# Loading, folding and splitting the weights of two graph-attention layers a stage earlier

## The chip, the cores and the metric

The kernel runs on one core of a Trainium2 chip. The metric is the device time of one execution in microseconds (us); a kernel's time is the median of its runs.

## The reference

A block over 10000 nodes with 512 features: layer norm, then the sum of the input, a two-layer graph attention network and a linear-attention mixer; then a second layer norm and a mixture of eight small experts, added on top. What matters here is the graph attention (heads H = 4, C = 256):

```python
def gat_conv(x, src, dst, W, a_src, a_dst, bias):
    h = (x @ W).reshape(n, H, C)
    al_s = jnp.einsum('nhc,hc->nh', h, a_src)
    al_d = jnp.einsum('nhc,hc->nh', h, a_dst)
    e = jax.nn.leaky_relu(al_s[src] + al_d[dst], 0.2)
    w = jnp.exp(e - segment_max(e, dst)[dst])
    alpha = w / segment_sum(w, dst)[dst]
    out = segment_sum(h[src] * alpha[:, :, None], dst)
    return out.reshape(n, H * C) + bias
h = relu(gat_conv(xn, src, dst, W1, a_src1, a_dst1, b1))   # W1: 512 x 1024
h = relu(gat_conv(h, src, dst, W2, a_src2, a_dst2, b2))    # W2: 1024 x 1024
gnn = h @ Wfc + bfc                                        # Wfc: 1024 x 512
```

## The kernel before

The kernel is written engine by engine. Every stage is a block with one instruction stream per engine; the streams meet in semaphores, and at the end of a stage its semaphores are cleared behind a barrier of all engines. The order of instructions in each stream is fixed by hand. SyncE (SP), ScalarE (ACT) and GpSimd (POOL) issue the DMAs.

The stages follow each other:

- `edges` (L140) sorts the 12500 edges into items of 64 slots, each item belonging to one of 79 tiles of 128 nodes, and loads the first weights.
- `dense_in` has two parts. `weights_in` (L369) prepares W1 and the mixer's weights. `tiles_in` (L470) then goes over the 79 tiles, 39 trips of two and one more: statistics, normalised rows, their transpose, the product with W1 and the keys and values of the mixer. Every fp32 product is made of three, with the operands split in a high part (rounded to the fp32r type) and a low part. GpSimd scatters the edges' slots into a table in device memory in the first half of these tiles.
- `gat` runs twice. First `gat_weights` (L805) prepares the weight that follows the layer: W2 behind layer 1, Wfc behind layer 2. For layer 1 it also turns the slot table into source and destination numbers (L873 to L883), and folds W2 with the attention vectors: for each of eight row chunks k, GpSimd multiplies by a_src (L862) and VectorE by a_dst (L889), and VectorE sums each product by head (L890, L892), which gives eight more columns of the weight, the logit columns. ScalarE makes the high part (L847); GpSimd and VectorE take turns at the low part (L850). Layer 2 has no fold, only the split. Then `gat_items` (L919) goes over the items in a loop of two: gather the edges' rows (POOL, L1049), softmax weights (VectorE and ScalarE), sum by destination, and, for each finished state, its transpose (L1315), bias and ReLU (ScalarE L1120), the split (ScalarE L1127, VectorE L1198, POOL L1062), and the product with the next weight (TensorE L1321).
- `tail` adds the mixer and the experts.

A row of the node table, and of the weight with its logit columns, has 1040 columns: two halves of 512 features, 4 source logits and 4 destination logits each; the last 4 columns carry the softmax denominator.

In a tile of `tiles_in`, VectorE's order is: statistics of the next tile (`stats`, L632 to L643), den columns (L654), `sums` (L675, L676), `low` (L648, needs ScalarE's L579, which needs TensorE's transposes L731), the key features (L660, L663, L666), the low parts of rows and keys (L680, L670). ScalarE's order: square roots (L568), x_norm (L572), the eviction of h (L592), L579, the exponential (L597), ReLU (L598) and two high parts (L601, L603). TensorE's: product with W1 and with the key weights (both L739), the next tile's transposes (L731, which wait for x_norm and for L592), keys times rows (L749).

Before the loop of `gat_items` the first two items are worked off out of the loop; each engine's stream has its own opening. VectorE's is `prepare`, `softmax_exponents`, `softmax_weights` and `combine` for items 0 and 1, in an order that interleaves them.

Of the kernel before, what the change touches and what calls it, by code (L numbers as in the profile page):

```python
# [12 lines left out]
P = 128  # L13
# [93 lines left out]
def build(nc, x, src, dst, W1, as1, ad1, b1, W2, as2, ad2, b2, Wfc, bfc, qkv_w, qkv_b, out_w, out_b,  # L107
# [10 lines left out]
    with keep:  # L118
# [18 lines left out]
        with ExitStack() as st:  # L137
            wq = st.enter_context(nc.sbuf_tensor("wq", [P, 2, KD, D], f32r))
            with ExitStack() as first:
                sem = semaphores(nc, first)  # L140
                pre = dict(w1=first.enter_context(nc.sbuf_tensor("w1_stage", [P, KD, ROW], f32)),
                           qkv=first.enter_context(nc.sbuf_tensor("qkv_stage", [P, 12, D], f32)),
                           att=first.enter_context(nc.sbuf_tensor("att_rep", [P, 2, HC], f32)),
                           loaded=sem("weights_loaded"), src=dict(w1=W1, qkv=qkv_w, att=(as1, ad1)))
                edges(nc, K, pre, src, dst, dram)
                dense_in(nc, K, pre, wq, x, qkv_b, gamma, beta, bfc, out_b, dram)
            gat(nc, K, 1, b1, W2, as2, ad2, dram["h1t"], dram["h2t"], dram)
            gat(nc, K, 2, b2, Wfc, None, None, dram["h2t"], dram["yt"], dram)
            tail(nc, K, wq, out_w, Wr, br, fW1, fb1, fW2, fb2, out, dram)
# [204 lines left out]
def dense_in(nc, K, pre, wq, x, qkv_b, gamma, beta, bfc, out_b, dram):  # L354


    with ExitStack() as st:
        def sb(name, shape, dt=f32):
            return st.enter_context(nc.sbuf_tensor(name, shape, dt))

        w1 = sb("w1", [P, 2, KD, ROW], f32r)
        wkv = sb("wkv", [P, 2, KD, 2 * D], f32r)
        bkv = sb("bkv", [P, 2 * D])
        with ExitStack() as prep:
            weights_in(nc, K, pre, prep, w1, wkv, bkv, wq, qkv_b, gamma, beta)
        tiles_in(nc, K, st, w1, wkv, bkv, x, bfc, out_b, dram)
# [103 lines left out]
def tiles_in(nc, K, st, w1, wkv, bkv, x, bfc, out_b, dram):  # L470
    def sb(name, shape, dt=f32):
# [5 lines left out]
    xb = sb("x_rows", [P, 2, D])  # L477
# [4 lines left out]
    xn = sb("x_norm", [P, D])  # L482
    xt = sb("x_norm_t", [P, 2, 2, D], f32r)
    ho = sb("h_rows", [P, 2, ROW])
    ke = sb("k_exp", [P, D])
    kf = sb("k_feat", [P, D])
    kp = sb("k_feat_parts", [P, 2, D], f32r)
    xp = sb("x_norm_parts", [P, 2, 2, D], f32r)
    ksum = sb("k_feat_sums", [P, D])
    one = sb("one_column", [P, 1])  # L490
    sx = sb("x_sum", [P, 2, D])
    bias = sb("last_biases", [P, 2, D])
    gt = sb("x_by_k", [P, KD, D])
# [12 lines left out]
             "a_dve bn_seen slot_free slot_copied sum_ready").split()  # L506
# [9 lines left out]
    def _(e):  # L516
# [7 lines left out]
        with e.Fori(0, TRIPS - 1) as t:  # L524
            it = e.snap(t)
            for p in range(2):
# [3 lines left out]
                keep_sum(i, p)  # L530
        e.wait_ge(S["sum_ready"], NT - 2)
# [95 lines left out]
    def _(e):  # L627
# [22 lines left out]
        def body(i, it, p, ahead=True):  # L650
# [50 lines left out]
        with e.Fori(0, TRIPS) as t:  # L701
            it = e.snap(t)
            c.base, c.n = e.snap(it * A_STEPS + A_START), 0
# [3 lines left out]
        c.base, c.n = 0, A_STEPS * TRIPS + A_START  # L707
# [84 lines left out]
def gat(nc, K, layer, bias, W, att_s, att_d, table, result, dram):  # L792

    WO = ROW if layer == 1 else D
    with ExitStack() as st:
        w = st.enter_context(nc.sbuf_tensor(f"w_next{layer}", [P, 2, KH, WO], f32r))
        bcol = st.enter_context(nc.sbuf_tensor(f"bias_c{layer}", [P, KH], f32))
        with ExitStack() as prep:  # L800
            gat_weights(nc, K, prep, layer, w, bcol, bias, W, att_s, att_d, dram)
        gat_items(nc, K, st, layer, w, bcol, table, result, dram["xst"])


def gat_weights(nc, K, st, layer, w, bcol, bias, W, att_s, att_d, dram):  # L805
    def sb(name, shape, dt=f32):
        return st.enter_context(nc.sbuf_tensor(f"{name}{layer}", shape, dt))

    sem = semaphores(nc, st, str(layer))

    WO = ROW if layer == 1 else D
    ws = sb("w_stage", [P, KH, WO])
    arep = sb("att_rep", [P, 2, HC])
    tmp = sb("att_prod", [P, 2, 2, HC])
    raw = sb("slots_raw", [IG, 4, SLOTS], i32)
    si, di = sb("slots_src_i", [IG, 4, SLOTS], i32), sb("slots_dst_i", [IG, 4, SLOTS], i32)
    sf = sb("slots_f", [IG, 2, 4, 2, SLOTS])
    ps = [st.enter_context(nc.psum_tensor(f"ps_slots{layer}{i}", [2 * SLOTS, NITEMS], f32)) for i in range(2)]
    s_in, a_in, b_in, parts, turned, w_hi, pool_prod, folded, pool_lo, dv = (sem(n) for n in (
        "slots_loaded", "att_loaded", "bias_loaded", "slots_parts", "slots_turned", "gw_hi", "gw_products", "gw_folded",  # L820
        "gw_lo_pool", "gw_dve"))
    w_in = [sem(f"gw_loaded{k}_") for k in range(KH)]
    block = st.enter_context(nc.Block())


    def product_part(row):
        return halves(row) if layer == 1 else row

    def plain(row):
        return paired(row) if layer == 1 else row  # L830

    @block.sync
    def _(e):
        if layer == 1:
            e.dma_start(raw[:, :, :], dram["slots"].ap().rearrange("(g i s) o -> i g (s o)", i=IG, s=SLOTS)).then_inc(s_in, 16)
            for j, a in enumerate((att_s, att_d)):
                e.dma_start(arep[:, j, :], a.rearrange("(o h) c -> o (h c)", o=1).to_broadcast([P, HC])).then_inc(a_in, 16)
        for k in range(KH):
            e.dma_start(product_part(ws[:, k, :]), plain(W[k * P:(k + 1) * P, :])).then_inc(w_in[k], 16)
        e.dma_start(bcol[:, :], bias.rearrange("(k p) -> p k", p=P), allow_slow_non_contiguous=True).then_inc(b_in, 16)  # L840
        e.wait_ge(b_in, 16)

    @block.scalar
    def _(e):
        for k in range(KH):
            e.wait_ge(w_in[k], 16)
            e.activation(product_part(w[:, 0, k, :]), product_part(ws[:, k, :]), ACT.Copy).then_inc(w_hi, 1)  # L847

    def low(e, k):
        return e.tensor_tensor(product_part(w[:, 1, k, :]), product_part(ws[:, k, :]), product_part(w[:, 0, k, :]).bitcast(f32),  # L850
                               ALU.subtract)

    @block.gpsimd
    def _(e):
        if layer == 1:
            e.wait_ge(a_in, 32)
        for k in range(KH):
            if layer == 1:
                e.wait_ge(w_in[k], 16)
                if k >= 2:  # L860
                    e.wait_ge(folded, k - 1)
                e.tensor_tensor(paired(tmp[:, 0, k % 2, :]), halves(ws[:, k, :]), paired(arep[:, 0, :]), ALU.mult).then_inc(pool_prod, 1)  # L862
            if k % 2 == 0:
                e.wait_ge(w_hi, k + 1)
                low(e, k).then_inc(pool_lo, 1)
        e.wait_ge(pool_lo, KH // 2)

    @block.vector
    def _(e):
        c = Chain(e, dv)  # L870
        if layer == 1:
# [12 lines left out]
            e.wait_ge(a_in, 32)  # L884
        for k in range(KH):
            if layer == 1:
# [1206 lines left out]
```

## Time and profile before

| What | us |
|---|---|
| median of 3 runs | 4026.35 |
| lowest, highest run | 4025.38, 4028.09 |
| the profiled execution's own time | 4027.59 |
| its span, first to last instruction | 4026.0 |
| TensorE busy (PE) | 3717.7 (92%) |
| VectorE busy (DVE) | 2511.0 (62%) |
| ScalarE busy (ACT) | 2019.1 (50%) |
| GpSimd busy (POOL) | 997.3 (25%) |
| mean granted TensorE clock | 0.972 |

The profile shows one execution. PE is the matmul row of TensorE and PEld its weight loads, which overlap the matmuls; a busy TensorE is not one at its peak. The clock is the share of full speed that was granted. SPq, ACTq and POOLq are DMAs issued on these engines' queues. An instruction's row gives its start, its duration and, in brackets, the idle time of the engine before it with what ended it. Where a row merges several instructions (x8), it gives the time from the first to the last.

### The profile page before, as it was taken

The numbers are of one execution on the slowest core, as the hardware profiler recorded it, in microseconds if no ns is written. First come the engines' busy times: TensorE is split into PE (matmuls) and PEld (weight loads), VectorE is DVE, ScalarE is ACT, GpSimd is POOL, SyncE is SP. The second block draws the span as 40 slices with busy tenths as digits, with TensorE's granted clock in tenths as the row PEclk, the third lists the DMA queues.
The fourth block names the chain that finished last, engine by engine and source line by source line (L and its number), as shares of the span: only waits on it lengthen the run. The fifth ranks groups of instructions, "written<-read, shape, count | busy, mean of one in ns | idle before, by whom it ended". The sixth has DMA issues, their size and how long they took to land. (4 is left out here: it accounts for less than half of the span.)

```text
span 4026.0 us, 78544 instructions
## 1 busy us (share of the span) xinstructions
PE 3717.7 (92%) x20988; PEld 3127.7 (78%) x20988; DVE 2511.0 (62%) x7699; ACT 2019.1 (50%) x5055; POOL 997.3 (25%) x1370
## 2 busy tenths in 40 slices
PE   3699999999929999999999969999996899999997
PEld 1599999999829999999999946666664677777775
DVE  9666666666575555555555567777775566666665
ACT  0466666666524454444544446666663343443442
POOL 0333331000042222222222233333332122222221
PEclk9999999999959999999999979999998999999998
DMA  1234343333222222222222234444444323323320
GB/s 64 63 137 134 134 141 131 136 131 136 108 80 83 87 86 88 83 83 89 84 89 84 77 121 132 133 132 131 132 135 118 102 89 101 104 89 99 104 83 35
DMA packets 236893, 419.86 MB, mean 104 GB/s; under 512 B 34730, under 2 KB 116778, under 8 KB 236858
## 3 DMA queue, kind: packets, MB, share of 16 engines
q1 hardware_dynamic: 190138, 293.91, 23.0%
q10 hardware_dynamic: 24896, 84.03, 5.3%
q0 software_dynamic: 21824, 41.50, 3.5%
q8 instruction: 15, 0.25, 0.0%
q14 instruction: 20, 0.16, 0.0%
HBM read 254.25 MB, written 188.37 MB: 110 GB/s over the span
## 5 line engine op out<-in xcount | busy, mean ns | idle before, releaser
L1321 PE MATMUL ps_h<-w_next,features_t_parts 128*128 128x346 f32 (+2 forms) x7680 | 1545.7, 347 | 0.0
L1321 PEld LDWEIGHTS ps_h<-w_next,features_t_parts 128*128 128x128 f32 x7680 | 1238.2, 189 | 109.7 <-issue 53.0
L1120 ACT ACTIVATE features_t<-ps_t,bias_c 128x128 f32<-128x128 f32 x1296 | 370.6, 369 | 279.5 <-PE ps_t L1315 272.8
L739 PE MATMUL ps_h<-w,x_norm_t 128*128 128x346 f32 x2844 | 466.5, 321 | 1.6 <-DVE x_norm_t L648 1.6
L1062 POOL TENSOR_TENSOR features_t_parts<-features_t,features_t_parts 128x512 fp32r<-128x512 f32 x160 | 204.1, 1276 | 1052.0 <-ACT features_t_parts L1127 1052.0
L739 PEld LDWEIGHTS ps_h<-w,x_norm_t 128*128 128x128 f32 x2844 | 458.1, 189 | 8.4 <-issue 1.9
L1106 ACT ACTIVATE weights_steep<-ps_b,exponent_shifts 128x64 f32<-128x64 f32 x656 | 215.7, 329 | 490.3 <-DVE exponents L1218 490.3
L1205 DVE TENSOR_REDUCE edge_max<-ps_b 128x4 f32<-128x256 f32 x164 | 68.8, 420 | 398.1 <-PE ps_b L1291 398.1
L1243 DVE SCALAR_TENSOR_TENSOR state<-state,base_scale,ps_a 128x256 f32<-128x256 f32 x648 | 266.9, 472 | 1.9 <-PE ps_a L1307 1.9
L1927 PE MATMUL ps_rot<-g_xn_t,wq 128*128 128x512 f32 x960 | 244.9, 405 | 14.9 <-DMA g_xn_t<-x_norm_t_parts 14.9
L1962 PE MATMUL ps_rot<-mix_out_w,g_q_parts 128*128 128x512 f32 x960 | 243.3, 402 | 1.7
L749 PE MATMUL ps_g<-k_feat_parts,x_norm_parts 128*128 128x512 f32 x960 | 240.9, 399 | 1.4 <-DVE k_feat_parts L670 1.4
L1315 PE MATMUL ps_t<-ident,state 128*128 128x128 f32 x1296 | 204.7, 281 | 32.1 <-DVE state L1243 29.5
L739 PE MATMUL ps_k<-wkv,x_norm_t 128*128 128x512 f32 x948 | 233.4, 395 | 0.0
L1049 POOL DMA_INDIRECT edge_rows<-h_table,edge_index x166 | 180.4, 1087 | 197.5 <-issue 156.0
L1927 PEld LDWEIGHTS ps_rot<-g_xn_t,wq 128*128 128x128 f32 x960 | 179.1, 191 | 58.2 <-issue 13.4
L1315 PEld LDWEIGHTS ps_t<-ident,state 128*128 128x128 f32 x1296 | 149.5, 141 | 91.8 <-issue 61.5
L1107 ACT ACTIVATE weights_flat<-ps_b,exponent_shifts 128x64 f32<-128x64 f32 x656 | 218.8, 333 | 0.0
L1962 PEld LDWEIGHTS ps_rot<-mix_out_w,g_q_parts 128*128 128x128 f32 x960 | 174.3, 188 | 51.1 <-DVE g_z L1789 14.1
L1127 ACT ACTIVATE features_t_parts<-features_t 128x512 fp32r<-128x512 f32 x322 | 205.1, 637 | 5.1
L739 PEld LDWEIGHTS ps_k<-wkv,x_norm_t 128*128 128x128 f32 x948 | 176.3, 188 | 34.4
L749 PEld LDWEIGHTS ps_g<-k_feat_parts,x_norm_parts 128*128 128x128 f32 x960 | 174.3, 188 | 36.3 <-DVE k_feat_parts L670 1.9
(353 smaller groups left out, 5893.6 us busy)
## 6 DMA issues: line engine op xcount, KB each, us to landing
state<-h_table SPq DMA_DIRECT2D x166, 520.0 KB, 3.5
h_table<-next_rows SPq DMA_DIRECT2D x80, 520.0 KB, 2.7
h_table<-h_rows ACTq DMA_DIRECT2D x79, 520.0 KB
g_xn_t<-x_norm_t_parts SPq DMA_DIRECT2D x80, 512.0 KB, 6.1
x_norm_t_parts<-x_norm_t ACTq DMA_DIRECT2D x79, 512.0 KB, 3.5
x_sum_rows<-x_sums SPq DMA_DIRECT2D x82, 256.0 KB
gnn_out<-next_rows SPq DMA_DIRECT2D x80, 256.0 KB, 2.1
x_sums<-x_sum SPq DMA_DIRECT2D x79, 256.0 KB, 3.0
```

The costliest lines, as they stand in the source:

```text
L739: last = e.matmul(o, xt[:, p, a, k * P:(k + 1) * P], w[:, b, k, c0:c1], start=(k == 0 and n == 0), stop=(k == KD - 1 and n == 2))
L749: last = e.matmul(psg[k][:, :], xp[0:rows, p, a, k * P:(k + 1) * P], kp[0:rows, b, :], start=False, stop=(final and m == 2))
L1062: e.tensor_tensor(ft[:, p, 1, D:HC], ff[:, 1, :], ft[:, p, 0, D:HC].bitcast(f32), ALU.subtract).then_inc(S["second_ready"], 1)
L1106: e.activation(steep[:, h, :], psb[:, cols], ACT.Exp, bias=shift[:, h:h + 1])
L1107: last = e.activation(flat_e[:, h, :], psb[:, cols], ACT.Exp, bias=shift[:, HEADS + h:HEADS + h + 1], scale=0.2)
L1120: last = e.activation(ff[:, j, b * P:(b + 1) * P], pst[:, b * P:(b + 1) * P], ACT.Relu, bias=bcol[:, 4 * j + b:4 * j + b + 1])
L1127: e.activation(ft[:, p, 0, j * D:(j + 1) * D], ff[:, j, :], ACT.Copy).then_inc(S[("first_hi", "second_hi")[j]], 1)
L1243: last = e.scalar_tensor_tensor(state[:, 2 + p, head_at(h):head_at(h) + C], flat[:, bass.ds(o + head_at(h), C)], cs[:, h:h + 1], a, ALU.mu ...
L1315: last = e.transpose(pst[:, b * P:(b + 1) * P], state[:, 2 + p, chunk_at(k):chunk_at(k) + P], K["ident"][:, :])
L1321: last = e.matmul(out, ft[:, p, a, k * P:(k + 1) * P], w[:, b, k, c0:c1], start=(k == 0 and n == 0), stop=(k == KH - 1 and n == 2))
L1927: last = e.matmul(bank("q", j)[:, :], wq[:, w, k, j * P:(j + 1) * P], xt[:, m, k, :], start=(k == 0 and n == 0), stop=(k == KD - 1 and n = ...
L1962: last = e.matmul(bank("o", j)[:, :], qp[:, m, k, j * P:(j + 1) * P], T["mw"][:, w, k, :], start=(k == 0 and n == 0), stop=(k == KD - 1 an ...
```

## The change

- W2 goes to SBUF during the first tiles of `tiles_in`: one chunk of 128 rows per trip for eight trips, issued by SP, into a tile `w_raw1` that stays until the layers end. Its space served as the stage for W1 before. The tiles of `tiles_in` now share the space of the stage for the mixer's weights.
- The fold of W2 moves into `tiles_in`, to VectorE alone: in the first 16 trips, one multiplication of 512 columns and one sum by head per tile, between `sums` and `low`; eight trips for a_src, eight for a_dst. VectorE's loop is split into three.
- The slot numbers get a block of their own, `slots_in`, between `tiles_in` and layer 1. `gat_weights` is gone.
- In the opening of `gat_items` ScalarE makes the eight high parts and VectorE the eight low parts, all columns at once, placed between the steps of items 0 and 1. TensorE waits for all eight before its loop.
- Wfc is loaded by one DMA of 2 MB, which ScalarE issues at the start of layer 1's items. The bias columns are loaded by SP in the opening, behind the first two state loads.

```diff
 def build(...)
+                raw1 = layers.enter_context(nc.sbuf_tensor("w_raw1", [P, KH, ROW], f32))
...
+                raw2 = layers.enter_context(nc.sbuf_tensor("w_raw2", [P, KH, D], f32))
+                slots_in(nc, K, dram)
+                gat(nc, K, 1, b1, raw1, (raw2, Wfc), dram["h1t"], dram["h2t"], dram)
+                gat(nc, K, 2, b2, raw2, None, dram["h2t"], dram["yt"], dram)
...
 def tiles_in(...): SP
+        def load_weights(k):
+            e.dma_start(w_flat[:, bass.ds(k * ROW, ROW)].rearrange("p (a b) -> p a b", a=2)[:, :, 0:2 * C],
+                        W[bass.ds(k * P, P), :].rearrange("p (a b) -> p a b", a=2)).then_inc(S["w_in"], 16)
...
+        for j, a in enumerate((att_s, att_d)):
+            e.dma_start(att[:, j, :], a.rearrange("(o h) c -> o (h c)", o=1).to_broadcast([P, HC])).then_inc(S["att_in"], 16)
+        load_weights(0)
+        with e.Fori(0, KH - 1) as t:
+            it = e.snap(t)
+            body(it)
+            e.wait_ge(S["w_in"], it * 16 + 16)
+            load_weights(it + 1)
+        with e.Fori(KH - 1, TRIPS - 1) as t:
+            body(e.snap(t))
+        e.wait_ge(S["w_in"], 16 * KH)
...
 def tiles_in(...): VectorE
+        def fold(k, p, j):
+            if p == 0:
+                e.wait_ge(S["w_in"], k * 16 + 16)
+            c.link(e.tensor_tensor(prod[:, :], w_flat[:, bass.ds(k * ROW + p * HALF, 2 * C)], att[:, j, p * 2 * C:(p + 1) * 2 * C], ALU.mult))
+            c.link(e.reduce_sum(w_flat[:, bass.ds(k * ROW + (ALS, ALD)[j] + 2 * p, 2)], prod[:, :].rearrange("p (h c) -> p h c", h=2), axis=AX.X))
...
                 sums(i + 1, it if p == 0 else it + 1, 1 - p)
+                if folded:
+                    fold(folded[0], p, folded[1])
                 low(i + 1, 1 - p)
...
+        e.wait_ge(S["att_in"], 32)
+        for j in range(2):
+            with e.Fori(0, KH) as t:
+                k = e.snap(t)
...
+                for p in range(2):
+                    body(e.snap(it * 2 + p), it, p, folded=(k, j))
...
+        with e.Fori(2 * KH, TRIPS) as t:
...
 def gat_items(...): SP
         load(0, 0)
         load(1, 1)
+        e.dma_start(bcol[:, :], bias.rearrange("(k p) -> p k", p=P), allow_slow_non_contiguous=True).then_inc(S["b_in"], 16)
...
 def gat_items(...): ScalarE
+        if first:
+            e.dma_start(coming[0][:, :, :], coming[1].rearrange("(k p) n -> p k n", p=P)).then_inc(S["coming_in"], 16)
+            e.wait_ge(S["w_whole"], 1)
+        for k in range(KH):
+            e.activation(wh[:, k, 0:WC], raw[:, k, 0:WC], ACT.Copy).then_inc(S["w_hi"], 1)
         exps(0)
         alphas(0)
         exps(1)
+        e.wait_ge(S["b_in"], 16)
         features(0, 0)
...
 def gat_items(...): VectorE
+        if first:
+            e.tensor_copy(raw[:, :, ALS2:DEN], raw[:, :, ALS:ALD]).then_inc(S["w_whole"], 1)
...
+        def weights_low(*ks):
+            for k in ks:
+                e.wait_ge(S["w_hi"], k + 1)
+                e.tensor_tensor(wl[:, k, 0:WC], raw[:, k, 0:WC], wh[:, k, 0:WC].bitcast(f32), ALU.subtract).then_inc(S["w_lo"], 1)
+
+        weights_low(0, 1)
         prepare(0, 0, 0)
         base = [base_of(e, i) for i in range(2)]
         softmax_exponents(0, 0, 0, base[0])
+        weights_low(2, 3)
         softmax_weights(0, 0, base[0])
         prepare(1, 0, 1)
+        weights_low(4)
         softmax_exponents(1, 0, 1, base[1])
         combine(0, 0, base[0])
+        weights_low(5)
         softmax_weights(1, 1, base[1])
+        weights_low(6, 7)
...
 def gat_items(...): TensorE
         turn(0, 0, 1)
+        e.wait_ge(S["w_lo"], KH)
```

## Rows read from the trace of the kernel before

**Rows 1.** Busy time by stretch (from:to, length, engines' busy us, clock, DMA share, GB/s).

```profile
200.00:1090.00 890.00, 890.00 (x4861) 807.32 (x4860) 546.00 (x1357) 586.52 (x909) 155.95 (x273) 1.00 0.38 134
...
1097.00:1193.00 96.00, 19.46 (x102) 16.90 (x101) 64.56 (x101) 14.30 (x32) 41.37 (x25) 0.54 0.23 76
...
1113.00:1117.00 4.00, 3.69 (x16) 3.49 (x16) 0.17 (x2) 0.00 (x0) 0.00 (x0) 0.50 0.99 377
...
1170.50:1176.50 6.00, 0.00 (x0) 0.00 (x0) 0.79 (x4) 0.00 (x0) 3.10 (x5) 0.50 0.73 220
```

**Rows 2.** Instructions in order of time (start, us, what, idle before), weight block.

```profile
1117.22 0.44 DVE L883 COPY slot_dst<-ps_slots 128x280 f32<-128x280 f32 x1
...
1144.28 3.39 DVE L889 TENSOR_TENSOR att_prod<-w_stage,att_rep 128x1024 f32<-128x1024 f32 x1
...
1165.85 1.22 DVE L850 TENSOR_TENSOR w_next<-w_stage,w_next 128x1024 fp32r<-128x1024 f32 x1
...
1167.71 0.33 DVE L905 TENSOR_TENSOR w_next<-w_stage,w_next 128x64 fp32r<-128x64 f32 x2
...
1169.87 0.23 DVE L1164 TENSOR_TENSOR ident_twice<-ident 128x64 f32<-128x64 f32 x1 [1.83 <-DVEq L1161]
```

**Rows 3.** The same view, the opening of layer 1's items.

```profile
1176.47 0.17 DVE L1189 CAST edge_logit_high<-edge_rows 128x4 fp32r<-128x4 f32 x1 [5.21 <-DMA edge_rows<-h_table,edge_index]
...
1180.38 0.31 ACT L1106 ACTIVATE weights_steep<-ps_b,exponent_shifts 128x64 f32<-128x64 f32 x1 [52.74 <-DVE exponents L1218]
...
1182.25 0.42 DVE L1225 TENSOR_TENSOR weights<-weights_steep,weights_flat 128x256 f32<-128x256 f32 x1 [1.91 <-ACT weights L1109]
...
1185.99 0.42 DVE L1205 TENSOR_REDUCE edge_max<-ps_b 128x4 f32<-128x256 f32 x1 [0.89 <-PE ps_b L1291]
...
1192.82 0.69 DVE L1198 TENSOR_TENSOR features_t_parts<-features_t,features_t_parts 128x512 fp32r<-128x512 f32 x1 [1.14 <-ACT features_t_parts L1127]
...
1193.76 1.21 PE L1321 MATMUL ps_h<-w_next,features_t_parts 128*128 128x346 f32 x3
```

**Rows 4.** Groups of instructions by line (count, busy us, mean ns, idle), 1000 to 1350 us.

```profile
L847 ACT ACTIVATE w_next<-w_stage 128x1024 fp32r<-128x1024 f32 x8 | 8.5, 1057 | 22.9 <-DMA w_stage<-in_L_gnn_W_dram 22.9
...
L890 DVE TENSOR_REDUCE w_stage<-att_prod 128x4 f32<-128x1024 f32 x8 | 9.8, 1220 | 0.3
```

**Rows 5.** Instructions in order of time, between layers 1 and 2.

```profile
2318.78 3.67 SPq L839 DMA_DIRECT2D w_stage<-in_L_gnn_Wfc_dram  x8
...
2324.61 3.32 ACT L847 ACTIVATE w_next<-w_stage 128x512 fp32r<-128x512 f32 x5 [0.86 <-DMA w_stage<-in_L_gnn_Wfc_dram]
...
2330.53 0.96 POOL L1065 MEMSET edge_rows<- 128x1040 f32 x1 [1.64 <-POOLq L91]
...
2354.18 0.69 DVE L1198 TENSOR_TENSOR features_t_parts<-features_t,features_t_parts 128x512 fp32r<-128x512 f32 x1 [1.14 <-ACT features_t_parts L1127]
```

**Rows 6.** Instructions in order of time, two tiles of the dense stage.

```profile
301.71 0.69 DVE L676 TENSOR_TENSOR x_sum<-x_sum,last_biases 128x512 f32<-128x512 f32 x1
...
303.92 0.69 DVE L648 TENSOR_TENSOR x_norm_t<-ps_h,x_norm_t 128x512 fp32r<-128x512 f32 x1 [1.51 <-ACT x_norm_t L579]
...
304.52 0.69 DVE L660 TENSOR_TENSOR ps_k<-ps_k,bkv 128x512 f32<-128x512 f32 x1
...
308.55 0.48 POOL L548 COPY slot_of<-pos 125x1 int32 x1 [1.50 <-DMA slot_table<-slot_of]
...
311.43 2.67 PEld L739 LDWEIGHTS ps_k<-wkv,x_norm_t 128*128 128x128 f32 x12
...
311.53 0.16 DVE L643 SCALAR_TENSOR_TENSOR stat<-mean_var,stat 128x1 f32 x1
...
312.70 1.41 ACT L592 ACTIVATE h_rows<-ps_h,stat 128x346 f32<-128x346 f32 x3
...
314.22 0.52 PEld L731 LDWEIGHTS ps_h<-ident,x_norm 128*128 128x128 f32 x4
...
315.65 0.69 DVE L648 TENSOR_TENSOR x_norm_t<-ps_h,x_norm_t 128x512 fp32r<-128x512 f32 x1 [1.34 <-ACT x_norm_t L579]
```

More of the change, by code:

```diff
@@ L476, in tiles_in @@
     ps = lambda name, w=D: st.enter_context(nc.psum_tensor(name, [P, w], f32))
-    xb = sb("x_rows", [P, 2, D])
+    rest = stage[:, :, :].rearrange("p a d -> p (a d)")
+    xb = rest[:, 0:2 * D].rearrange("p (b d) -> p b d", b=2)
+    sx = rest[:, 2 * D:4 * D].rearrange("p (b d) -> p b d", b=2)
+    gt = rest[:, 4 * D:8 * D].rearrange("p (k d) -> p k d", k=KD)
+    xn, ke, kf, ksum = (rest[:, (8 + j) * D:(9 + j) * D] for j in range(4))
+    att = sb("next_att_rep", [P, 2, HC])
+    prod = sb("next_att_prod", [P, D])
     bn = sb("bn", [P, 6])
@@ L805, in gat_weights @@
[L805 to L834, printed above, removed]
-            e.dma_start(raw[:, :, :], dram["slots"].ap().rearrange("(g i s) o -> i g (s o)", i=IG, s=SLOTS)).then_inc(s_in, 16)
[L836 to L871, printed above, removed]
@@ new lines, in gat, with slots_in, sb, _ @@
+        gat_items(nc, K, st, layer, raw, wh, wl, bcol, bias, coming, table, result, dram["xst"])
+def slots_in(nc, K, dram):
+    with ExitStack() as st:
+        def sb(name, shape, dt=f32):
+            return st.enter_context(nc.sbuf_tensor(name, shape, dt))
+        sem = semaphores(nc, st)
+        raw = sb("slots_raw", [IG, 4, SLOTS], i32)
+        si, di = sb("slots_src_i", [IG, 4, SLOTS], i32), sb("slots_dst_i", [IG, 4, SLOTS], i32)
+        sf = sb("slots_f", [IG, 2, 4, 2, SLOTS])
+        ps = [st.enter_context(nc.psum_tensor(f"ps_slots{i}", [2 * SLOTS, NITEMS], f32)) for i in range(2)]
+        s_in, parts, turned, dv = (sem(n) for n in ("slots_loaded", "slots_parts", "slots_turned", "slots_dve"))
+        block = st.enter_context(nc.Block())
+        @block.sync
+        def _(e):
+            e.dma_start(raw[:, :, :], dram["slots"].ap().rearrange("(g i s) o -> i g (s o)", i=IG, s=SLOTS)).then_inc(s_in, 16)
+        @block.vector
+        def _(e):
+            c = Chain(e, dv)
@@ L916, in _, with gat_items @@
             last.then_inc(turned, 1)
-def gat_items(nc, K, st, layer, w, bcol, table, result, sums):
+def gat_items(nc, K, st, layer, raw, wh, wl, bcol, bias, coming, table, result, sums):
     def sb(name, shape, dt=f32):
@@ L929, in gat_items @@
     OW = ROW if first else D
+    WC = DEN if first else D
     SH = HEADS * SLOTS
@@ L1320, in product @@
                 for n, (a, b) in enumerate(((0, 0), (0, 1), (1, 0))):
-                    last = e.matmul(out, ft[:, p, a, k * P:(k + 1) * P], w[:, b, k, c0:c1],
+                    last = e.matmul(out, ft[:, p, a, k * P:(k + 1) * P], (wh, wl)[b][:, k, c0:c1],
                                     start=(k == 0 and n == 0), stop=(k == KH - 1 and n == 2))
```

87 lines of the change are left out of this document (31 added, 56 removed).

## The prediction

> **What bounds the kernel now.** I read the busy times by stretch first, because the engine shares of the whole span are averages over stages with different limits. Between 200 and 1090 us, in the tiles of the dense stage, TensorE is busy for the whole 890 us at full granted clock, with VectorE at 546 us; between 1097 and 1193 us TensorE works for 19.46 of 96 us and VectorE for 64.56, at a mean clock of 0.54 [rows 1]. So the kernel is bound by TensorE almost everywhere, except in holes where a stage prepares its weights. The largest is the one at 1097 to 1193 us, the smaller one lies between the two attention layers. The second view, the instructions of the holes in order of time, shows what fills them; the third, the same view of two dense tiles, shows how much room the work has that moves there. The chain of waits names lines of the last stage only and tells nothing of these places.
>
> **Boundary before layer 1.** The reader is to see in [rows 2] that VectorE finishes the slot numbers (line 883) at 1117.22 + 0.44 = 1117.66 us, then works on products, reductions and splits of the weights until the last split (line 905) ends at 1168.04, and that the items' block of layer 1 starts 1.83 us later, at 1169.87. The change leaves the slot numbers in a block of their own and takes the rest out. With the same handover the items start at 1117.66 + 1.83 = 1119.49: **-50.4 us**. The added copy of the logit columns, VectorE's first there, is of a kind with the 0.33 us row and runs in the 6.6 us for which VectorE waits on the first gather.
>
> The opening of the items now carries the split: eight ScalarE copies, then eight VectorE subtractions of 1036 columns, and an issue of 2 MB of the other weight on ScalarE's queue ahead of them.
> - ScalarE. A copy of 1024 columns took 1.06 us [rows 4], so eight take at most 8.5 us. With the wait for VectorE's copy and one issue (0.46 us each by the eight of line 839 [rows 5]) they end 9.3 us after VectorE's start; queued behind are the first exponentials, which come at 1180.38 - 1169.87 = 10.5 us [rows 3]. Cost 0; if the issue took over 1.2 us longer than that, the excess would show.
> - VectorE. One subtraction alone took 1.22 us (line 850 [rows 2]); back to back I take 1.14, since the end of one overlaps the next by 0.08 us, as line 660 starts 0.09 before line 648 ends [rows 6]. Numbers 0 and 1 fall into the wait for the gather. Numbers 2 and 3 (2.37) fall into an idle stretch of 1.91: +0.46. Number 4 fits into 0.89 but for 0.26, and a later wait for TensorE takes that up. Number 5 (+1.14) and numbers 6 and 7 (+2.28) stand ahead of line 1198, which before waited 1.14 us for ScalarE. Line 1198 releases the first product at 1193.76 [rows 3], and TensorE's new wait for all eight ends no later. Sum 0.46 + 1.14 + 2.28 - 1.14 = **+2.7 us**. Bounds: 0 if all fits, 9.8 if all eight show.
> - The gather. The first edge rows landed at 1176.47, while the core moved 220 GB/s from 1170.5 to 1176.5 us [rows 1, 3]. The 2 MB would take 5.6 us alone at the 377 GB/s of the weight loads [rows 1]. As a third queue beside two they should slow a gather, not stop it. The row has no such mix: bounds 0 (the holes between 220 and 377 GB/s take it) and 5.6 (all of it goes ahead). I take **+1.5**, nearer the first end, since the core had room. The bias load now sits behind two state loads on SP and is awaited by ScalarE ahead of line 1120, over 20 us after its issue: 0.
>
> Boundary 1 is -50.4 + 2.7 + 1.5 = -46.2 us.
>
> **Boundary before layer 2.** Here the whole weight block goes. Its first load was issued at 2318.78, and the items of layer 2 began with POOL's memset at 2330.53 [rows 5]. The items now begin where that block began: **-11.8 us**. The subtractions have 512 columns: 0.69 us for one (line 676), 0.61 back to back [rows 6]. The first five lie in the same idle stretches as above; three, 1.83 us, stand ahead of line 1198, which waits 1.14 us here too [rows 5]: **+0.7**. ScalarE's copies (five in 3.32 us [rows 5]) are done before the exponentials. The weight itself was loaded a layer earlier, so ScalarE's wait at the end of layer 1 costs nothing. Boundary 2: -11.1 us.
>
> **The dense tiles.** In 32 of 79 tiles VectorE gets one multiply of 512 columns and one reduction of 512 to 2, between line 676 and line 648. SP gets one more issue per pair of tiles (0.46 us) and a wait for the load of a pair ago; queued behind is the load of x rows, which waits for VectorE anyway: 0. VectorE's wait for the attention vectors stands ahead of the loop, with all its tiles queued behind; 1 MB at 377 GB/s takes 2.8 us and lies beside the first tile's statistics: 0, at most those 2.8 us once. The dense stage moves 134 GB/s [rows 1], which leaves the weight loads room.
>
> The room: after line 676 ends, VectorE idles 1.51 us in one tile of a pair and 1.34 in the other, waiting for ScalarE [rows 6]. The fold: multiply 0.61 behind line 676, a wait for it 0.03, a register address 0.1, the reduction, the wait 0.04. The reduction of 1024 to 4 took 1.22 [rows 4], so 512 take about 0.68, near line 676's 0.69. Sum 1.46 us: it fits into 1.51 and is over 1.34 by 0.12. What is late next if it runs over: line 648, with it the bias add, line 597's exponential, the key features, the next tile's statistics (line 643, 311.53), x_norm and line 592 (312.70), which ends at 314.11; TensorE turns the next tile at 314.22, when its previous weight load had ended at 314.10 [rows 6]. So that loop through VectorE and ScalarE is as long as TensorE's, within about 0.1 us, and an overrun is paid in every tile although VectorE is only 61% busy. I take 0.12 in 16 tiles: **+2 us**. Bounds: 0 (it fits; a gain is excluded, since only work is added) and 41 us, if the multiply takes half of the 3.39 us that line 889 took beside POOL [rows 2] and the reduction and addresses 1.0: 2.7 - 1.43 = 1.27 in 32 tiles.
>
> On that upper end. In this trace a two-input instruction of 1024 columns took 3.39 us with POOL on the same kind of work and 1.22 without [rows 2], and POOL does run its scatter in these tiles; but there POOL's copy is the one that stretches (0.48 us at 308.55), and VectorE's two-input lines stay at 0.69 [rows 6]. The Trainium skill, GPSIMD Engine Reference, section 1 (Specifications), says that GpSimd's SBUF interfaces are shared with VectorE and that an instruction with two SBUF inputs contends; the multiply is one. By that rule it would be slow in all 32 tiles (4002, rival 3), by the dense rows not (3971).
>
> **Sum.** The profiled execution took 4027.59 us: 4027.6 - 46.2 - 11.1 + 2 = 3972.3. The median of the runs is 4026.35, 1.2 lower: **3971 us**.
>
> **The rivals.**
> 1. The fold overruns in every tile by 0.2 to 0.6 us (register addresses dearer than 0.1, the reduction near 1 us): 32 x 0.35 = 11 us instead of 2, 3980, up to 3988. For it: the room is 1.34 and my sum 1.46, with nothing to spare. Against: half the columns of a 1.22 us row should not take 1 us [rows 4].
> 2. The opening is slower: the split shows in full (9.8 instead of 2.7) or the 2 MB go ahead of the gather (5.6 instead of 1.5). 3975 to 3982, say 3979. For it: the issue of the 2 MB is ScalarE's first work there, ahead of the gather. Against: 1.91, 0.89 and 1.14 us of idle time [rows 3], which the 9.8 leave out.
> 3. The multiply contends with POOL throughout: 1.70 + 0.77 = 2.47 us, 1.04 over the mean room, 33 us in 32 tiles instead of 2: 4002.
> 4. Slower than before: the fold as a brake of the dense loop. It decides once the overrun eats both boundaries, 57.3 / 32 = 1.79 us per tile, that is a fold of 3.2 us: the multiply at 1.70, the reduction at the 1.22 of the wide one, and 0.3 of waits and addresses. At 3.6 us the time is 4038. Against it: everything in [rows 6] with 512 columns takes 0.69.
> 5. Better than the sum: everything fits in the dense tiles and the gather comes as before, 3967 or a little less.
>
> **How the numbers follow.** Chances: the forecast (3966 to 3977) 0.62, rival 1 0.18, rival 2 0.10, rival 3 0.04, rival 4 0.02, rival 5 0.04. The range 3963 to 3988 takes in rivals 1, 2 and 5 and leaves out 3 and 4 and the ends of the others. A change of 0.2%, 8 us, is about what a measurement of this kernel tells from none. Faster by more than that: all but rival 4 and a little, 0.97; within it 0.01; slower 0.02.
>
> **What would show it.** In the changed kernel's profile: layer 1's first product about 30 us after the slot numbers' end (1193.76 - 1117.66 - 46.2), not 76; POOL's memset as layer 2's first instruction, with no weight load before it; line 648 in the folded tiles still waiting for ScalarE, with the period of a pair at 23.4 to 23.6 us (now two times 11.73, 303.92 to 315.65). A pair at 24 us or more makes rival 1 or 3 right. A first gather more than 8 us after the items' start makes rival 2 right. The prediction is wrong if the two holes don't shrink by some 46 and 11 us, or if the pairs of tiles with a fold are over 0.3 us longer than those without.

## The result and the profile after

The changed kernel takes 3971.62 us (median of 4 runs, 3970.79 to 3972.01), the kernel before 4026.44 in the runs beside it (4025.38 to 4028.09): ratio 0.9865, 95% interval 0.9849 to 0.9880. The forecast was 3971. The profiled execution took 3970.79 us, its span 3969.1, and it is read here in the order of the prediction's steps. The lines of the file have moved: before's 676 is 709 now, 648 is 672, 883 is 877, 1198 is 1183.

First the instructions in order of time (start, duration, what, and in brackets the idle time ahead and what ended it), from the slot numbers' end to layer 1's first product; they answer to [rows 2, 3].

```profile
1116.33 0.44 DVE L877 COPY slot_dst<-ps_slots 128x280 f32<-128x280 f32 x1
1117.72 1.04 DVE L1143 COPY w_raw<-w_raw 128x32 f32<-128x32 f32 x1 [0.95 <-PEq L91]
1117.76 0.96 POOL L1038 MEMSET edge_rows<- 128x1040 f32 x1 [471.50 <-POOLq L91]
1118.04 0.40 ACTq L1104 DMA_DIRECT2D w_raw<-in_L_gnn_Wfc_dram  x1
1118.79 7.76 ACT L1107 ACTIVATE w_high<-w_raw 128x1036 fp32r<-128x1036 f32 x8 [22.97 <-DVE w_raw L1143]
...
1119.85 1.08 POOL L1022 DMA_INDIRECT edge_rows<-h_table,edge_index  x1 [0.88 <-POOL edge_index L1018]
...
1126.58 0.17 DVE L1174 CAST edge_logit_high<-edge_rows 128x4 fp32r<-128x4 f32 x1 [4.31 <-DMA edge_rows<-h_table,edge_index]
...
1130.38 2.38 DVE L1235 TENSOR_TENSOR w_low<-w_raw,w_high 128x1036 fp32r<-128x1036 f32 x2
1130.49 0.31 ACT L1079 ACTIVATE weights_steep<-ps_b,exponent_shifts 128x64 f32<-128x64 f32 x1 [3.95 <-DVE exponents L1203]
...
1143.17 2.38 DVE L1235 TENSOR_TENSOR w_low<-w_raw,w_high 128x1036 fp32r<-128x1036 f32 x2
1145.46 0.68 DVE L1183 TENSOR_TENSOR features_t_parts<-features_t,features_t_parts 128x512 fp32r<-128x512 f32 x1
...
1146.78 0.66 PE L1293 MATMUL ps_p<-ident,alpha 128*128 128x128 f32 x2 [2.94 <-issue]
...
1147.09 0.64 PE L1316 MATMUL ps_h<-w_high,features_t_parts 128*128 128x346 f32 x1
```

The weight block is gone: the items begin 0.95 us behind the slot numbers (1116.77). From the slot numbers' end to layer 1's first product (line 1316) it is 30.32 us now and was 76.10 [rows 2, 3], so **-45.8**. Inside the opening the reader is to see three things. ScalarE's eight copies hide (it idles 3.95 us again before the exponentials). The gather lands 6.73 us after its issue. And TensorE starts its loop (line 1293) only 1.23 us after the last low part (1143.17 + 2.38), with "issue" and not VectorE named as what it waited for.

The same view between the layers, answering to [rows 5].

```profile
2268.07 0.36 SPq L1004 DMA_DIRECT2D h_table<-next_rows  x1
...
2271.90 0.96 POOL L1038 MEMSET edge_rows<- 128x1040 f32 x1 [12.26 <-POOLq L91]
...
2279.79 0.17 DVE L1174 CAST edge_logit_high<-edge_rows 128x4 fp32r<-128x4 f32 x1 [3.62 <-DMA edge_rows<-h_table,edge_index]
...
2295.64 1.29 DVE L1235 TENSOR_TENSOR w_low<-w_raw,w_high 128x512 fp32r<-128x512 f32 x2
...
2297.93 0.66 PE L1293 MATMUL ps_p<-ident,alpha 128*128 128x128 f32 x2 [1.09 <-DVE w_low L1235]
...
2298.24 0.78 PE L1316 MATMUL ps_h<-w_high,features_t_parts 128*128 128x512 f32 x1
```

The same places before the change:

```profile
2314.65 0.36 SPq L1031 DMA_DIRECT2D h_table<-next_rows  x1
...
2338.05 0.17 DVE L1189 CAST edge_logit_high<-edge_rows 128x4 fp32r<-128x4 f32 x1 [4.59 <-issue]
...
2355.01 1.64 PE L1321 MATMUL ps_h<-w_next,features_t_parts 128*128 128x512 f32 x3
```

POOL's memset follows layer 1's last store by 3.83 us; before it was 15.88 (to the memset at 2330.53 of [rows 5]), with the weight loads between. That is -12.05. From the memset to the first product it is 26.34 us, 1.86 more than the 24.48 of before: 0.37 up to the first instruction on the gathered rows (line 1174, before 1189) and 1.49 behind it. Boundary 2: **-10.2**.

Last a tile with a fold, VectorE alone, answering to [rows 6].

```profile
299.76 0.69 DVE L709 TENSOR_TENSOR stage<-stage,last_biases 128x512 f32<-128x512 f32 x1
300.37 0.69 DVE L678 TENSOR_TENSOR next_att_prod<-w_raw,next_att_rep 128x512 f32<-128x512 f32 x1
301.20 0.69 DVE L679 TENSOR_REDUCE w_raw<-next_att_prod 128x512 f32 x1
301.92 0.69 DVE L672 TENSOR_TENSOR x_norm_t<-ps_h,x_norm_t 128x512 fp32r<-128x512 f32 x1
...
311.50 0.71 DVE L709 TENSOR_TENSOR stage<-stage,last_biases 128x512 f32<-128x512 f32 x1
```

The fold stands between line 709's end (300.45) and line 672's start (301.92), 1.47 us, where VectorE idled 1.51 and 1.34 before. Line 672 names no wait any more: ScalarE's copy for it had ended at 301.81, 0.11 us earlier. All the same the tiles keep step, 11.74 us here. From the first tile's line 709 to the last one's it is 911.10 us against 910.26 before: **+0.84**.

The three sum to -55.2. The spans differ by 56.9. The rest is the start: TensorE's first transposes of the dense stage (line 774, before 731) begin at 158.99 us in this profile and at 160.91 before, 1.92 earlier, behind the preparation of the first weights, whose instructions the change doesn't touch. In the profiles of the experiments, which leave that preparation alone too, this start lay anywhere from 159.31 to 160.99 us. So the medians cannot tell effects of 1 us here; below such effects are read in their place.

### The profile page after: what moved, and what is told of

Same layout as the page of the kernel before. It is cut to its first block and busy times, and to the rows that moved or that the text cites. A ratio compares the mean times of both kernels' runs of the same rounds, so it can differ in the third digit from the quotient of the medians.

```text
span 3969.1 us, 78768 instructions
## 1 busy us (share of the span) xinstructions
PE 3713.6 (94%) x20988; PEld 3122.7 (79%) x20988; DVE 2515.6 (63%) x7743; ACT 2012.3 (51%) x5055; POOL 965.9 (24%) x1354
## 3 DMA queue, kind: packets, MB, share of 16 engines
q1 hardware_dynamic: 188986, 291.82, 23.4%
## 5 line engine op out<-in xcount | busy, mean ns | idle before, releaser
L1316 PE MATMUL ps_h<-w_high,features_t_parts 128*128 128x346 f32 (+2 forms) x5120 | 1500.1, 351 | 0.0
L1316 PEld LDWEIGHTS ps_h<-w_high,features_t_parts 128*128 128x128 f32 x5120 | 920.7, 189 | 99.2 <-issue 53.0
L1316 PE MATMUL ps_h<-w_low,features_t_parts 128*128 128x346 f32 (+2 forms) x2560 | 869.0, 339 | 0.0
L1316 PEld LDWEIGHTS ps_h<-w_low,features_t_parts 128*128 128x128 f32 x2560 | 484.9, 189 | 10.6
```

The source lines that it names most:

```text
L1316: last = e.matmul(out, ft[:, p, a, k * P:(k + 1) * P], (wh, wl)[b][:, k, c0:c1], start=(k == 0 and n == 0), stop=(k == KH - 1 and n == 2))
```

## The experiments

All are edits of the changed kernel ("after"). Times are medians beside after's 3971.62; an opening is counted from the slot numbers' end (layer 1) or POOL's memset (layer 2) to the first product, 30.32 and 26.34 us in after.

**A second fold in every folded tile.** Is the room that the fold went into really used up?

```diff
                 if folded:
                     fold(folded[0], p, folded[1])
+                    c.link(e.tensor_tensor(prod[:, :], w_flat[...], att[...], ALU.mult))
+                    c.link(e.reduce_sum(again[:, :], prod[...], axis=AX.X))
```

> The kernel after, with a second multiply and a second reduce of the same shapes behind the fold of each of the 32 folded tiles, the second reduce into two columns that nobody reads; nothing left out. Theory: in the folded tiles the one fold just fills VectorE's idle time, and the loop through VectorE and ScalarE is as long as TensorE's, so nearly all of a second 1.47 us is paid in each tile: 32 x 1.47 = 47 us less a little slack, 3971.6 + 40 to 47 = 4012 to 4019, pair period in the folded half 25.9 to 26.3 where it is 23.4 to 23.5. Rival: TensorE alone sets the tile, VectorE was still idle a quarter of the time in this stretch, so a second fold costs as little as the first (under 1 us in all) and 10 us at most: 3972 to 3982, pair period under 24.0.

Measured: 4016.17 us (4012.74 to 4017.81). The dense stage, first tile to last, took 954.54 us, 43.4 more than after: 1.36 of each 1.47 us is paid. The two rows below are busy time by stretch (from:to, length, busy us of PE, PEld, DVE, ACT, POOL, clock, DMA share, GB/s), the folded half of after and of this kernel.

```profile
200.00:540.00 340.00, 340.00 (x1855) 306.62 (x1854) 247.40 (x580) 224.55 (x348) 118.10 (x209) 1.00 0.43 144
```

```profile
200.00:590.00 390.00, 361.91 (x1904) 311.17 (x1904) 293.91 (x654) 229.72 (x355) 134.12 (x232) 1.00 0.39 130
```

And in order of time, one tile of this kernel.

```profile
303.51 0.63 PE L777 MATMUL ps_h<-ident,stage 128*128 128x128 f32 x4 [0.58 <-ACT h_rows L617]
...
306.48 0.69 DVE L673 TENSOR_TENSOR x_norm_t<-ps_h,x_norm_t 128x512 fp32r<-128x512 f32 x1
...
307.23 6.00 PE L785 MATMUL ps_h<-w,x_norm_t 128*128 128x346 f32 x36 [0.34 <-DVE x_norm_t L673]
```

VectorE is 73% busy with one fold and 75% with two, yet the second stalls TensorE: its transposes (line 777) now wait 0.58 us for ScalarE's eviction of h, and its products (line 785) 0.34 us for VectorE's low part; in after neither waits (lines 774 and 782 at 300.57 and 303.76). The theory holds and the rival falls. A busy share of 73% was no slack, since nearly all of the rest is waiting inside a loop as long as the tile.

**The fold left out.** The logit columns are filled with zeros once instead, so layer 2's attention logits are left out of what the kernel computes.

```diff
                 sums(i + 1, it if p == 0 else it + 1, 1 - p)
-                if folded:
-                    fold(folded[0], p, folded[1])
...
         e.wait_ge(S["att_in"], 32)
+        e.memset(raw[:, :, ALS:HALF], 0.0)
```

> The kernel after without the fold: the eight logit columns of layer 1's weights are filled with zeros once ahead of the dense loop, so layer 2's attention logits are left out of the computation; the loads of the weights stay. Theory: the fold cost about 0.84 us in all (offset of the tiles against the kernel before), so 3970.8, pair period 23.43 throughout. Rival: the overrun of the fold was hidden by a start that drifted, or the loads of the weights cost part of the 0.84 us: then the pair period in tiles 19 to 33 stays at 23.51 without the fold and the time at 3971.6.

Measured: 3972.25 us (3971.05 to 3973.53), no difference that the times can show. In place, the starts of line 709 (707 here) in the second, the 36th and the last tile; after first, then this kernel.

```profile
168.82 0.69 DVE L709 TENSOR_TENSOR stage<-stage,last_biases 128x512 f32<-128x512 f32 x1
569.88 0.69 DVE L709 TENSOR_TENSOR stage<-stage,last_biases 128x512 f32<-128x512 f32 x1
1074.04 0.69 DVE L709 TENSOR_TENSOR stage<-stage,last_biases 128x512 f32<-128x512 f32 x1
```

```profile
170.73 0.69 DVE L707 TENSOR_TENSOR stage<-stage,last_biases 128x512 f32<-128x512 f32 x1
571.26 0.71 DVE L707 TENSOR_TENSOR stage<-stage,last_biases 128x512 f32<-128x512 f32 x1
1075.44 0.69 DVE L707 TENSOR_TENSOR stage<-stage,last_biases 128x512 f32<-128x512 f32 x1
```

Over the folded tiles it is 401.06 us with the fold and 400.53 without: by this pair of profiles the fold costs 0.53 us in all. The other profiles widen that: the seven kernels with one fold per tile took 401.06 to 401.85 us here, the next one, which has no fold in the tiles, 400.11, and before the change it was 400.34. So the cost lies between 0.5 and 1.7 us, at 1.1 from mean to mean, and most of the spread is in the first pair of tiles.

Nor is the cost even. Behind that first pair, a pair of tiles took 23.40 to 23.45 us in the first eight trips of after and 23.43 to 23.48 in this kernel; in the second eight 23.50 to 23.53 against 23.44 to 23.47, with one of 23.77 where the second loop begins. Why the second eight differ from the first, no run tells.

Behind the folded tiles it is 504.16 and 504.18, where before took 503.71, so some 0.45 of after's 0.84 comes where no kernel folds. What that is, no run tells either (the loads of the weights are in both kernels, and end within the first 16 tiles). Theory and rival each had part of it.

**The fold behind the tiles.** The loads stay a stage ahead, the 32 folds follow the last tile on VectorE.

```diff
-                if folded:
-                    fold(folded[0], p, folded[1])
...
         body(NT - 1, TRIPS, 0, ahead=False)
+        for j in range(2):
+            for k in range(KH):
+                for p in range(2):
+                    fold(k, p, j)
```

> The kernel after, with the fold's 32 multiplies and 32 reduces taken out of the dense tiles and run one behind the other on VectorE behind the last tile of the dense stage; the weights are loaded in that stage all the same. Theory: loading a stage ahead is worth little by itself, the gain of the first boundary is that the fold lies beside TensorE's work; behind the last tile it stands alone: 32 x 1.47 = 47 us, less the 0.5 us that it cost in the tiles and 2 to 4 us beside TensorE's last products: 3971.6 + 43 to 46 = 4014 to 4018, slots' end to first product unchanged at 30.3 us. Rival: the loads of the weights were what the removed block waited for, and the fold behind the tiles runs beside the end of the dense stage and the start of the next block: under 3995.

Measured: 4012.91 us (4011.05 to 4014.87), 41.3 above after. In order of time:

```profile
1092.27 0.68 DVE L678 TENSOR_TENSOR next_att_prod<-w_raw,next_att_rep 128x512 f32<-128x512 f32 x1
...
1138.55 1.29 DVE L756 COPY stage<-ps_g 128x512 f32<-128x512 f32 x2
...
1139.89 8.76 PE L827 MATMUL ps_k<-wkv,stage 128*128 128x128 f32 x64 [42.38 <-DVE stage L756]
```

The folds take 46.3 us, and TensorE stands for 42.38 of them. The theory holds; its range began 1 us too high. So the load ahead with the fold left standing alone would have kept a hole of some 41 us at this boundary; most of the gain there is the fold beside TensorE's work. (Here VectorE does the whole fold, where before the change POOL had the multiplies by a_src.)

**The split in a block of its own**, ahead of both layers' openings.

```diff
+            @block.scalar
+            def _(e):
...
+                for k in range(KH):
+                    e.activation(wh[:, k, 0:WC], raw[:, k, 0:WC], ACT.Copy).then_inc(hi, 1)
+            @block.vector
+            def _(e):
...
+                for k in range(KH):
+                    e.wait_ge(hi, k + 1)
+                    e.tensor_tensor(wl[:, k, 0:WC], raw[...], wh[...], ALU.subtract).then_inc(lo, 1)
...
-        for k in range(KH):
-            e.activation(wh[:, k, 0:WC], raw[:, k, 0:WC], ACT.Copy).then_inc(S["w_hi"], 1)
...
-        weights_low(0, 1)
...
-        e.wait_ge(S["w_lo"], KH)
```

> The kernel after, with the split of both layers' weights (eight copies on ScalarE, eight low parts on VectorE) in a block of its own ahead of each layer's opening, the loads and the fold as they are. Theory: in the opening most of the split lies beside the gather and the softmax of the first items; in a block it stands whole: layer 1 about 1.0 (copy of the columns) + 7.8 (ScalarE) + 1.2 (last low part) + 1 to 2 of handover = 11 to 12, less the 3.3 us of the low parts and the trip count in the opening: +8; layer 2 4.3 + 0.7 + 1 to 2 = 6 to 7, less 2.2: +4.5; 3971.6 + 12.5 = 3984, 3981 to 3987. Rival: the low parts and copies in the opening cost as much there as in a block, since they stand on the path to the first product: 3971 to 3975.

Measured: 3985.81 us (3982.14 to 3986.16). In order of time:

```profile
1118.20 0.44 DVE L898 COPY slot_dst<-ps_slots 128x280 f32<-128x280 f32 x1
1119.59 0.18 DVE L858 COPY w_raw<-w_raw 128x32 f32<-128x32 f32 x1 [0.95 <-PEq L91]
...
1120.90 9.28 DVE L861 TENSOR_TENSOR w_low<-w_raw,w_high 128x1036 fp32r<-128x1036 f32 x8 [1.13 <-ACT w_high L853]
1131.14 0.96 POOL L1059 MEMSET edge_rows<- 128x1040 f32 x1 [476.22 <-POOLq L91]
...
1157.35 0.64 PE L1327 MATMUL ps_h<-w_high,features_t_parts 128*128 128x346 f32 x1
```

From 1118.64 to the first product it is 38.71 us, 8.4 more than in after; between the layers, from the last store to the first product, 35.58 against 30.17, 5.4 more. The theory had +8 and +4.5 and holds: most of the split lies in waits of the opening.

**The 2 MB loaded in layer 2 itself**, with the split staying in the opening.

```diff
         if first:
-            e.dma_start(coming[0][:, :, :], coming[1]...).then_inc(S["coming_in"], 16)
             e.wait_ge(S["w_whole"], 1)
+        else:
+            e.dma_start(coming[0][:, :, :], coming[1]...).then_inc(S["coming_in"], 16)
+            e.wait_ge(S["coming_in"], 16)
         for k in range(KH):
             e.activation(wh[:, k, 0:WC], raw[:, k, 0:WC], ACT.Copy).then_inc(S["w_hi"], 1)
```

> The kernel after, with the 2 MB of layer 2's weights loaded in the opening of layer 2 (ScalarE issues them at its start and waits), the split staying in that opening; nothing a stage ahead at this boundary. Theory: loading ahead is what counts: the 2 MB land about 12 us after their issue (11.9 in layer 1), the first two low parts stand ahead of the first prepare and end about 14.5 us after the start of layer 2 where the gather had landed after 7.9, so the opening of layer 2 is 26.3 + 6 to 7 = 32 to 33 us; layer 1's opening gives 1.5 back (28.8): 3971.6 + 5 = 3976 to 3978. Rival: moving the split out of its own block is the whole gain, the load is hidden behind the gather and the first softmax: opening of layer 2 under 27.5 us, time 3970 to 3972.

Measured: 3976.99 us (3974.27 to 3980.25). In order of time, the opening of layer 2:

```profile
2272.47 0.96 POOL L1038 MEMSET edge_rows<- 128x1040 f32 x1 [12.27 <-POOLq L91]
2272.74 0.41 ACTq L1105 DMA_DIRECT2D w_raw<-in_L_gnn_Wfc_dram  x1
...
2285.04 4.27 ACT L1108 ACTIVATE w_high<-w_raw 128x512 fp32r<-128x512 f32 x8 [16.80 <-DMA w_raw<-in_L_gnn_Wfc_dram]
```

ScalarE gets the weights 12.3 us after their issue. The opening takes 32.96 us (+6.6), layer 1's 29.00 (-1.3). The theory holds: at this boundary the early load matters, some 5 us of its 10. That is against one transfer of 2 MB. Before the change the same weight came in eight pieces, and ScalarE began on the first at 2321.54, 2.76 us after the loads' start [rows 5]; what loading in pieces within the opening would cost, no run tells.

**Three edits of the openings**, one at a time: the 2 MB issued behind layer 1's opening; low parts placed earlier; the trip count (the number of passes of the loop, which TensorE reads into a register) read ahead of TensorE's wait.

```diff
-            e.dma_start(coming[0][:, :, :], coming[1]...).then_inc(S["coming_in"], 16)
             e.wait_ge(S["w_whole"], 1)
...
         features(0, 1)
+        if first:
+            e.dma_start(coming[0][:, :, :], coming[1]...).then_inc(S["coming_in"], 16)
         n = pairs(e)
```

> The kernel after, with the 2 MB load of layer 2's weights issued by ScalarE just ahead of layer 1's loop and not at the start of its opening. Theory: the first gather of layer 1 came 1.48 us later than before (6.73 us after its issue against 5.25) because the 2 MB moved beside it; without them it lands 5.2 to 5.4 us after its issue and the opening is 1.4 us shorter, 3970.2. Rival: the gather was late because of VectorE's and POOL's new neighbours (copies and low parts in SBUF), then it stays at 6.7 us and the time at 3971.6. In layer 2 nothing changes by either.

Measured: 3971.05 us (3969.90 to 3973.03). In order of time:

```profile
1122.12 1.08 POOL L1022 DMA_INDIRECT edge_rows<-h_table,edge_index  x1 [0.88 <-POOL edge_index L1018]
...
1127.37 0.17 DVE L1175 CAST edge_logit_high<-edge_rows 128x4 fp32r<-128x4 f32 x1 [2.82 <-DMA edge_rows<-h_table,edge_index]
```

The gather lands 5.25 us after its issue, as before the change, and the opening is 28.82, down by 1.50. Over all profiles layer 1's first gather landed 5.25 to 5.43 us after its issue in the three without the 2 MB ahead of it, and 6.73 to 7.29 in the seven with it. The theory holds in its place; the time does not tell it.

```diff
-        weights_low(0, 1)
+        weights_low(0, 1, 2, 3, 4)
...
-        weights_low(2, 3)
+        weights_low(5, 6)
...
-        weights_low(4)
+        weights_low(7)
...
-        weights_low(5)
...
-        weights_low(6, 7)
```

> The kernel after, with the eight low parts of the weights placed otherwise in the opening of both layers: parts 0 to 4 ahead of the first prepare (while the gather is under way, 4.3 us of idle VectorE in layer 1), 5 and 6 where 2 and 3 stood, 7 where 4 stood, none behind. Theory: the parts 5 to 7 stand on the path to the first product, 3.6 us of VectorE in layer 1 and 2.0 in layer 2, of which TensorE's and ScalarE's own chain hides about a third: layer 1 about 2.5 us earlier, layer 2 about 1.3, 3967.8. Rival: the path to the first product runs through ScalarE's and TensorE's chain (alpha, aggregate, turn, features), the low parts lie beside it, no change: 3971 to 3972.

Measured: 3967.71 us (3967.33 to 3968.35). In order of time:

```profile
1122.45 5.83 DVE L1235 TENSOR_TENSOR w_low<-w_raw,w_high 128x1036 fp32r<-128x1036 f32 x5
...
1146.15 0.69 DVE L1183 TENSOR_TENSOR features_t_parts<-features_t,features_t_parts 128x512 fp32r<-128x512 f32 x1 [1.05 <-ACT features_t_parts L1100]
```

Openings 27.79 and 24.56, 2.53 and 1.78 shorter. Line 1183 waits 1.05 us for ScalarE again, as before the change [rows 3]. The theory holds.

```diff
-        e.wait_ge(S["w_lo"], KH)
         n = pairs(e)
+        e.wait_ge(S["w_lo"], KH)
```

> The kernel after, with TensorE's read of the loop's trip count placed ahead of its wait for the low parts of the weights and not behind it. Theory: TensorE stood 1.19 us (layer 1) and 1.00 us (layer 2) between the last low part's end and its first instruction of the loop because the register read and the loop's entry ran only behind the wait; before the change they ran ahead of time. With the read first the gap falls to 0.3 to 0.6 us, of which about 0.6 and 0.55 us go off the time: 3970.4. Rival: the gap is the time from a semaphore to TensorE's next instruction at a loop's entry, whatever stands where: gap and time stay.

Measured: 3971.77 us (3970.98 to 3974.04). In order of time:

```profile
1143.77 2.38 DVE L1235 TENSOR_TENSOR w_low<-w_raw,w_high 128x1036 fp32r<-128x1036 f32 x2
...
1146.48 0.66 PE L1293 MATMUL ps_p<-ident,alpha 128*128 128x128 f32 x2 [2.05 <-DVE w_low L1235]
```

TensorE goes on 0.33 us behind the last low part, not 1.23, and names VectorE as its releaser. In layer 2 the gap is 0.35 us and was 1.00. Openings 29.56 and 25.44, 0.76 and 0.90 shorter; but 0.33 of the 0.90 is a gather that landed earlier in this profile, and behind it the edit is worth 0.57. In its place the theory holds; in the time it is lost, as the layers' loops and the stages behind were 1.9 us longer in this profile, in code that is the same.

**All three together**, the three diffs above in one kernel.

> The kernel after, with all three edits of the openings: the 2 MB load issued behind layer 1's opening, low parts 0 to 4 ahead of the first prepare (5 and 6, then 7, in the next two places), the trip count read ahead of TensorE's wait. Theory: the early low parts already give 2.5 us (opening of layer 1 27.8 us) and 1.8 us (layer 2 24.6); with the earlier gather layer 1 gives about 1.2 more, since the five low parts fill 5.8 us and the gather then lands behind 5.25 us and not 7.0; the trip count gives nothing more, since the wait for the low parts no longer ends last: opening 26.6 and 24.6 us, time 3966.5. Rival: the three gains add up (1.5, 2.5 and 1.8, 0.8 and 0.9): openings 25.5 and 23.7 us, 3964.

Measured: 3965.45 us (3964.21 to 3968.99), ratio to the kernel before 0.985, interval 0.9836 to 0.9863; its median is 6.2 us under after's. In order of time:

```profile
1120.66 1.08 POOL L1022 DMA_INDIRECT edge_rows<-h_table,edge_index  x1 [0.88 <-POOL edge_index L1018]
1120.71 5.83 DVE L1236 TENSOR_TENSOR w_low<-w_raw,w_high 128x1036 fp32r<-128x1036 f32 x5
...
1126.45 0.25 DVE L1175 CAST edge_logit_high<-edge_rows 128x4 fp32r<-128x4 f32 x1
```

The openings take 26.58 and 24.95 us, where the theory had 26.6 and 24.6: the edits do not add up, since in layer 1 now the five low parts and not the gather end last, and TensorE's wait is met early. In layer 2 the gather landed 5.99 us after its issue, against 5.58 in the kernel with only the low parts placed earlier, which is the 0.4 over the theory. By its median this is the fastest version here, though its runs overlap those of the early low parts alone; 5.1 us of its gain stand in the openings, the rest is within the drift.

## Why the prediction was right

- *The block goes, -50.4.* Right: POOL's memset followed the slot numbers by 51.47 us before and by 0.99 after, 50.5 less.
- *ScalarE's copies and the issue, 0.* Right: the copies ended before ScalarE's next work was due, with 3.95 us to spare.
- *Low parts on the path, +2.7.* The place was right, the make-up was not. From the first instruction on the gathered rows to the first product it is 20.51 us and was 17.29 [rows 3], +3.2. Taking the late low parts off the path gave 2.5 us of the opening back; some 0.8 of it, the price that its own experiment shows, was TensorE's read of the trip count, which the new wait exposed. The prediction looked at what was queued behind that wait as products, not as a register read.
- *The gather behind 2 MB, +1.5.* Right, and shown by moving the load: 1.48, with 1.3 to 2.0 over all profiles. The size was a pick between 0 and 5.6 that no row decided, so its closeness is luck.
- *Boundary 2, -11.8 + 0.7.* The first term measured -12.05, the second +1.86. The mis-sized term is the second. About 0.9 of it are the low parts, near the 0.7; about 0.6 are the trip count, which is not in the sum; and 0.4 are a gather that came later, which is scatter: from the memset to the first instruction on its rows it took 7.89 us in after, 7.52 before, and 7.29 to 7.81 in four other profiles with this opening unchanged.
- *The dense tiles, +2.* The fold's duration was right (1.46, measured 1.47), and so was the loop through VectorE and ScalarE as the bound: the second fold paid 1.36 of 1.47. The size was two to four times too large (0.53 us by one pair of profiles, 1.1 over all of them): the first tenth of a microsecond of overrun is not paid in every tile. The sign that line 672 would still wait for ScalarE failed; the sign that a pair stays at 23.4 to 23.6 us held behind the first pair but for the one of 23.77 where VectorE's second loop begins.
- *The sum.* 3972.3 for a profiled execution of 3970.79 is partly luck: the boundaries came out 1.3 us dearer than forecast, the tiles 1.2 cheaper, and the start of the dense stage 1.9 earlier.

Of the rivals, 1 (tiles overrun by 0.2 to 0.6 us) did not happen, nor 2 by its time; its sign, a first gather more than 8 us after the items' start, did appear (1126.58 - 1117.76 = 8.8), but it was drawn too low, as the forecast's own +1.5 already led past it. Rival 5 did not happen, since the gather came later. Rival 3 is out for these tiles: the multiply took 0.68 to 0.69 us in all 32 tiles beside POOL's scatter, so the contention that rival 3 drew from the Trainium skill (GPSIMD Engine Reference, section 1) did not come about beside POOL's one-column copies and DMA issues. Rival 4 was not met, and its price of 3.2 us for a fold without gain looks right: with a fold of 2.9 us the time was still 10 us under the 4026.2 of before, 0.31 us per folded tile, which gives an estimate of 3.2 to 3.3 us.

What the gain consists of, from the runs that take one part back: fold beside TensorE's work 41 us, split inside the openings 14, layer 2's load ahead 5. They overlap and are not a sum.

## What to carry to other kernels

Idle time of an engine that is off the bound is room only up to the length of the loop that it stands in: take it from the gap in one tile, not from the busy share, and expect what goes well beyond it to be paid nearly in full. When a wait is moved ahead of a loop, look at what the sequencer still has to do behind it, register reads among them, and do that first. Work moved into an opening belongs in its first long wait for a transfer, not spread behind the steps that follow it.

## What the runs showed of the hardware

- A register read behind a met wait costs TensorE: 1.23 us from the last low part's end to its next instruction, 0.33 with the read ahead of the wait (in layer 2 1.00 and 0.35).
- The columns' copy (line 1143) took 1.04 us beside POOL's memset and ended 0.04 us after it; the same copy with POOL idle took 0.18 (line 858 of the kernel with the split in a block). A two-input instruction beside the same memset, line 1149 in layer 2's opening at 2272.24, took 0.22. (In layer 1 line 1149 stands behind the copy and ends with it.) The copy cost nothing here, since ScalarE, which waits for it, had 3.95 us to spare. The Trainium skill, SBUF — State Buffer, section Who interferes with whom, says that a VectorE copy in a two-port mode and a GpSimd instruction keep each other out for the whole of it, and that one with two SBUF inputs meets only GpSimd instructions that read SBUF. Both times agree; in which mode the copy ran, no run shows. By the logged starts the copy was first, by 0.04 us, and it was still the one kept out.
- One 2 MB transfer on ScalarE's queue put 1.48 us on a gather that had been issued 1.8 us after it (1.3 to 2.0 us over ten profiles).
